# A decoder layer on one core: self-attention maxima joined four heads at a time, and y copied to the cross queries inside the chip

## What was changed

Four heads' maxima of a self unit are now joined at a time, in two matmuls of eight columns, and written by one ScalarE operation of eight rows to four heads; the rows under the keys hold a pattern (`pick`, made by GpSimd, spread by ScalarE) that selects each head's two rows. The first ones rows of the keys are no longer filled by GpSimd, and its fill of `v_one` waits for y. Each of the three parts of y goes from `y2_hi` or `y2_lo` to the cross stack in four DMAs, one per head, with no store and read of `scratch`. The first half of k is issued by ScalarE (`restack` with `act`), and the first v leaves the start for slot -1. PLACES, LAST (order of the last steps) and FILLS are new throughout; of them the lines below are the ones that bear on the text.

```diff
--- before.py
+++ after.py
@@ -51,36 +51,35 @@
...
-    "first q": (0, 0.55), "first k": (0, -2), "first v": (-2, 0.95), "self value 0": (-2, 1.5),
...
-    "cross sums": (-1, 4.4), "self max 0": (-1, 5.1), "self max 1": (-1, 5.4), "self max 2": (-1, 8.55),
-    "self max 3": (0, 1.9), "cross max 0": (-1, 3.45), "cross max 1": (-1, 8.25), "den": (2, 1.45),
...
-    "store2": (4, 9.4), "q2": (0, 8.5), "ctx_hi": (-4, 6.25), "ctx_lo": (-4, 8.3), "ctx_t": (-1, 0.15),
...
+    "v_w": (-1, -1.5), "own v": (-1, -1), "self max 0": (-1, 5.95), "self max 1": (0, 1.65), "xt": (-3, -2),
...
+    "norm2": (4, 5.85), "store2": (4, 2.55), "q2": (-2, 7), "ctx_hi": (-4, 4.4), "ctx_lo": (-4, 8.4),
+    "ctx_t": (-1, -0.45), "k2": (-3, 1.15), "norm3": (3, -0.45), "codes": (3, 3.05), "turn1": (3, 4.9),
...
@@ -117,7 +116,7 @@
                 put(u, points[i], "values", u - 1, i)
             put(u, pace * 4 + PLACES[kind + " sums"][1], "sums", u - 1)
     for un in units:
-        for j in range(un.heads // 2):
+        for j in range(2):
             place(un.u, f"{un.kind} max {j}", "max", un.u, j)
         for name in ("den", "spread"):
             place(un.u, ("cross " if un.kind == "cross" else "") + name, name, un.u)
@@ -126,6 +125,8 @@
         put(PLACES["sign2"][0], PLACES["sign2"][1] + 2 * i, "sign", 1, i)
     for name in ("wo_t", "w1_t", "w2_t"):
         place(0, name, name, 0)
+    place(0, "v_w", "v_w", 0)
+    place(0, "own v", "v", 0)
     for b in range(B):
         if b == 1:
             for name in ("xt", "q", "k"):
@@ -134,7 +135,7 @@
         if b >= 2:
             for name in ("xt", "q", "k", "v"):
                 place(2 * b, name, name, b)
-        for name in ("proj", "norm2", "store2"):
+        for name in ("proj", "norm2"):
             place(2 * b, name, name, b)
 
         put(2 * b + 5, PLACES["q2"][1], "q2", b)
@@ -152,7 +153,7 @@
             slots[NU].append((name, un.u, sum(step[0] == name for step in slots[NU])))
         else:
             slots[NU].append((name, un.u) if name in ("den", "spread", "sums") else (name, un.b, un.c))
-    start = [("q_w", 0), ("k_w", 0), ("xt", 0), ("q", 0), ("k", 0), ("v_w", 0), ("v", 0)]
+    start = [("q_w", 0), ("xt", 0), ("k_w", 0), ("q", 0), ("k", 0)]
     return units, start, slots
 
 
@@ -258,7 +259,8 @@
         late_st = sb("late_st", [P, 2, 2, H2 // 2, C, S], F32R)
         mx = sb("mx", [P, 2, 8, 3])
         mx2 = sb("mx2", [P, 2, 4, 2], F32R)
-        mx_part = sb("mx_part", [P, 2, 8, 2, 2], BF16)
+        mx_part = sb("mx_part", [P, 2, 2, 2, 8], BF16)
+        pick = sb("pick", [P, 4])
         probs = sb("probs", [P, 2, HC * 384])
         summed = sb("summed", [P, 2, 512])
         rec = sb("rec", [P, C, 8])
@@ -365,14 +367,29 @@
 
         def row(un, j):
 
+            if un.kind == "self":
+                return q_own[MAXROW:MAXROW + 8, un.b % 2, 4 * j:4 * j + 4, un.c, :]
             of = slice(2 * j, 2 * j + 2)
-            if un.kind == "self":
-                return q_own[MAXROW:MAXROW + 2, un.b % 2, of, un.c, :]
             return cross("q", un.b)[MAXROW:MAXROW + 1, of, un.c, :]
 
         def prob(un, i):
             w = 384 if un.kind == "self" else 512
             return probs[:, un.u % 2, i * w:(i + 1) * w]
+
+        def restack(eng, b, name, c=None):
+
+            if b >= 2:
+                eng.wait_ge(s["t_full"], units[2 * (b - 2) + 1].end)
+            st, of = {"q": q_own, "k": k_own}[name], slice(0, C) if c is None else c
+            done = s[name + "_first"] if c == 0 else s[name + "_stacked"][b]
+            if name == "q":
+                pieces = (("hi", q_hi, (0, 1, 2)), ("mid", q_mid, (3, 4)), ("lo", q_lo, (5,)))
+            else:
+                pieces = (("hi", k_hi, (0, 3, 5)), ("mid", k_mid, (1, 4)), ("lo", k_lo, (2,)))
+            for part, src, rows in pieces:
+                eng.wait_ge(s[f"{name}_{part}_ready"], b + 1)
+                for g in rows:
+                    eng.dma_start(st[g:MAXROW:SPREAD, b % 2, :, of], src[:, of]).then_inc(done, 16)
 
         block = stack.enter_context(nc.Block())
 
@@ -396,21 +413,6 @@
                     sp.wait_ge(s[ready], b + 1)
                     sp.dma_start(cross("k", b)[g:MAXROW:3].bitcast(F32), part[:, b % 2].bitcast(F32)).then_inc(s["k2_in"][b], 16)
 
-            def restack(b, name, c=None):
-
-                if b >= 2:
-                    sp.wait_ge(s["t_full"], units[2 * (b - 2) + 1].end)
-                st, of = {"q": q_own, "k": k_own}[name], slice(0, C) if c is None else c
-                done = s[name + "_first"] if c == 0 else s[name + "_stacked"][b]
-                if name == "q":
-                    pieces = (("hi", q_hi, (0, 1, 2)), ("mid", q_mid, (3, 4)), ("lo", q_lo, (5,)))
-                else:
-                    pieces = (("hi", k_hi, (0, 3, 5)), ("mid", k_mid, (1, 4)), ("lo", k_lo, (2,)))
-                for part, src, rows in pieces:
-                    sp.wait_ge(s[f"{name}_{part}_ready"], b + 1)
-                    for g in rows:
-                        sp.dma_start(st[g:MAXROW:SPREAD, b % 2, :, of], src[:, of]).then_inc(done, 16)
-
             def cross_ones(b):
 
                 cross_free(sp, b)
@@ -418,23 +420,14 @@
                 sp.dma_start(cross("k", b)[MAXROW:MAXROW + 1].bitcast(F32),
                              cross("k", 0)[MAXROW:MAXROW + 1].bitcast(F32)).then_inc(s["cross_ones_in"], 16)
 
-            def regrouped(b, part, order):
-
-                return scratch[b, part].rearrange("(d h c) f -> " + order, d=R2, c=C)
-
-            def y2_store(b):
-                sp.wait_ge(s["y2_hi_ready"], b + 1)
-                sp.dma_start(regrouped(b, 0, "h d c f"),
-                             y2_hi[:].bitcast(F32)).then_inc(s["y2_out"][b], 16)
-                sp.wait_ge(s["y2_lo_ready"], b + 1)
-                sp.dma_start(regrouped(b, 1, "h d c f"),
-                             y2_lo[:].bitcast(F32)).then_inc(s["y2_out"][b], 16)
-
             def y2_stack(b):
-                sp.wait_ge(s["y2_out"][b], 32)
+
                 cross_free(sp, b)
-                for g, part in enumerate((0, 0, 1)):
-                    sp.dma_start(cross("q", b)[g:MAXROW:3].bitcast(F32), regrouped(b, part, "d h c f")).then_inc(s["q2_in"][b], 16)
+                for g, part, ready in ((0, y2_hi, "y2_hi_ready"), (1, y2_hi, "y2_hi_ready"), (2, y2_lo, "y2_lo_ready")):
+                    sp.wait_ge(s[ready], b + 1)
+                    for h in range(H2 // 2):
+                        sp.dma_start(cross("q", b)[g:MAXROW:3, h].bitcast(F32),
+                                     part[h * R2:(h + 1) * R2].bitcast(F32)).then_inc(s["q2_in"][b], 16)
 
             sp.dma_start(xs[:, 0], x[0].rearrange("(c p) f -> p c f", p=P)).then_inc(x_in[0], 16)
             for i in range(3):
@@ -447,13 +440,13 @@
                          w1.rearrange("(o p) f -> p o f", p=P)).then_inc(s["w1_in"], 16)
             for step in steps_in_order:
                 name, b = step[0], step[1]
-                if name in ("q", "k"):
-                    restack(b, name, 0 if b == 0 else None)
+                if name == "q" or name == "k" and b >= 1:
+                    restack(sp, b, name, 0 if b == 0 else None)
                 if name == "k" and b == 0:
-                    restack(b, "q", 1)
-                    restack(b, "k", 1)
+                    restack(sp, b, "q", 1)
+                    restack(sp, b, "k", 1)
                     sp.wait_ge(s["own_ones_ready"], 1)
-                    sp.dma_start(k_own[MAXROW:MAXROW + 2, 1], k_own[MAXROW:MAXROW + 2, 0]).then_inc(s["own_ones_in"], 16)
+                    sp.dma_start(k_own[MAXROW:MAXROW + 8, 1], k_own[MAXROW:MAXROW + 8, 0]).then_inc(s["own_ones_in"], 16)
                     cross_ones(1)
                 if name == "w1_t":
                     sp.wait_ge(s["sign_done"], 4)
@@ -471,8 +464,6 @@
                         sp.wait_ge(s["b1_split"], 2)
                         for g, part in enumerate((0, 1, 0)):
                             sp.dma_start(b1_st[g:g + 1].bitcast(F32), b1_part[:, part].bitcast(F32)).then_inc(s["b1_st_in"], 16)
-                if name == "store2":
-                    y2_store(b)
                 if name == "q2":
                     y2_stack(b)
                 if name == "k2":
@@ -511,6 +502,11 @@
             pool.wait_ge(s["ident_ready"], 1)
             pool.tensor_copy(identb[:], ident[:])
             pool.tensor_copy(identr[:], ident[:])
+            pool.affine_select(out=pick[:], in_=ones[:, 0:4], compare_op=ALU.is_ge, fill=0.0, base=-MAXROW,
+                               pattern=[[-2, 4]], channel_multiplier=1).then_inc(s["pick_step"], 1)
+            pool.wait_ge(s["pick_step"], 1)
+            pool.affine_select(out=pick[:], in_=pick[:], compare_op=ALU.is_ge, fill=0.0, base=MAXROW + 1,
+                               pattern=[[2, 4]], channel_multiplier=-1).then_inc(s["pick_ready"], 1)
             for c in range(C):
```

(91 more changed lines are left out.)

## The computation

```python
x = x + _L0_attn_ref(_layernorm(x), w_qkv, w_o)          # 16 heads of 16, causal
x = x + _L0_xattn_ref(_layernorm(x), ctx_2048, ctx_2048) # 8 heads over the 256 rows
x = x + _L0_ffn_ref(_layernorm(x), w1, b1, w2, b2)       # 256 -> 1024 -> 256, quantised codes

# self attention: scores = q k^T * HD**-0.5, masked above the diagonal, softmax, times v, times w_o^T
# cross attention: qh = q.reshape(b*8, 32, 256); kh and vh likewise from the context
#   softmax(qh^T kh / sqrt(32)) over the context positions, applied to vh
# bit_linear: rows normalised by their mean square, rounded to 255 levels, times sign(w) * mean|w|, plus bias
```

## Where the time went without the edit

| | before |
|---|---|
| three timed runs | 234.14, 237.14, 233.96 us; median 234.14 |
| the profiled execution, its own time | 234.96 us |
| the profiled execution, its span | 233.2 us |
| busy: PE / PEld / DVE / ACT / POOL | 202.4 / 145.4 / 154.1 / 150.6 / 124.0 us |
| mean granted TensorE clock | 0.963 |
| ScalarE idle until its first copy at 5.96 us | 3.89 us |
| first issue of the q stack / first scores on PE | 17.66 / 26.99 us |
| PE busy, 75 to 100 us | 24.71 us |
| SyncE, last issue of the store of `y2_lo` (L430), second sequence | 114.58 us |
| ScalarE idle before the third context's `ctx_hi` (L804) | 4.93 us |
| 16 matmuls of values, at 105.50 us | 0.79 us |

### One profiled run, no edit

The page is one execution under the profiler, slowest core; times in us unless marked ns, Lnnn a source line. Parts: engine busy times, 40 slices in busy tenths (PEclk is TensorE's granted clock), DMA queues, the critical chain, the costliest instruction groups (busy, mean ns, idle before and its releaser), DMA issues.

```text
span 233.2 us, 5046 instructions
## 1 busy us (share of the span) xinstructions
PE 202.4 (87%) x1800; PEld 145.4 (62%) x1800; DVE 154.1 (66%) x344; ACT 150.6 (65%) x289; POOL 124.0 (53%) x302
## 2 busy tenths in 40 slices
PE   8399599899789999999966987877888998998985
PEld 6188478668567877777754765545554755555664
DVE  2919365654746389667916978987897985772651
ACT  2313644987898658787916635348796979814951
POOL 4940225724743477635612202484586668888881
PEclk9859889999999999999995899999999999999999
DMA  6903434661720064577136656024000000000011
GB/s 167 346 26 79 103 83 118 186 209 49 197 73 3 24 163 110 146 178 178 19 121 174 150 173 184 8 84 138 1 0 1 25 12 14 22 22 4 0 46 48
DMA packets 18637, 21.50 MB, mean 92 GB/s; under 512 B 2434, under 2 KB 15410, under 8 KB 18226
## 3 DMA queue, kind: packets, MB, share of 16 engines
q1 hardware_dynamic: 18612, 21.17, 32.3%
HBM read 8.52 MB, written 3.15 MB: 50 GB/s over the span
## 4 chain that ended last, share of the span: by engine, by line
PE 37%; DVE 20%; POOL 16%; ACT 9%; issue 7%; DMA 5%; SPq 3%; POOLq 0%; DVEq 0%; ACTq 0%
PE ps_g L1065 11%; PE ps_v L1182 5%; PE ps_s L1106 5%; DVE mx L897 5%; PE ps_g L1055 5%; PE ps_t L1133 4%; DVE y L864 4%; POOL sc L540 3%; PE ps_g L1077 3%; DMA ctx_raw<-in_ctx 3%; SPq L412 3%; PE ps_s L1112 2%; ACT probs L726 2%; ACT own_st L732 2%; POOL sc L539 2%
## 5 line engine op out<-in xcount | busy, mean ns | idle before, releaser
L726 ACT ACTIVATE probs<-ps_t 128x384 f32<-128x384 f32 (+1 forms) x96 | 46.4, 531 | 10.9 <-PE ps_t L1133 10.4
L894 DVE TENSOR_REDUCE mx<-ps_s 128x3 f32<-128x384 f32 x64 | 33.0, 551 | 22.0 <-PE ps_s L1112 22.0
L732 ACT ACTIVATE own_st<-ps_g 2x512 bf16<-2x512 f32 x32 | 18.5, 584 | 11.1 <-PE ps_g L1077 10.5
L525 POOL TENSOR_SCALAR_AFFINE_SELECT probs<-probs 128x512 f32<-128x512 f32 x32 | 20.6, 645 | 9.1 <-ACT probs L726 9.1
L1106 PE MATMUL ps_s<-own_st 96*128 96x256 bf16 (+1 forms) x128 | 21.8, 253 | 2.9 <-DMA own_st<-k_lo 2.6
L532 POOL TENSOR_TENSOR rstd<-var_e,root 128x2 f32<-128x2 f32 (+1 forms) x16 | 10.1, 628 | 26.3 <-DVE var_e L859 26.3
L897 DVE TENSOR_REDUCE mx<-ps_s 128x2 fp32r<-128x512 f32 x32 | 21.2, 683 | 1.5 <-PE ps_s L1106 1.3
L600 POOL CAST mx_part<-mx 128x4 bf16<-128x4 f32 x32 | 6.7, 210 | 28.2 <-DVE mx L902 27.4
L1133 PE MATMUL ps_t<-own_st 98*128 98x256 bf16 (+1 forms) x128 | 20.9, 247 | 0.0
L1182 PE MATMUL ps_v<-probs,v_one 128*32 128x256 f32 (+1 forms) x256 | 14.7, 343 | 4.2 <-POOL probs L525 4.2
L1112 PE MATMUL ps_s<-mask,identb 128*128 128x256 bf16 x64 | 18.1, 282 | 0.0
(11 more groups left out here) (147 smaller groups left out, 514.9 us busy)
## 6 DMA issues: line engine op xcount, KB each, us to landing
w_raw<-in_L_ffn_w SPq DMA_DIRECT2D x2, 1024.0 KB, 6.8
early_st<-scratch SPq DMA_DIRECT2D x6, 256.0 KB, 4.2
late_st<-scratch SPq DMA_DIRECT2D x6, 256.0 KB, 3.7
own_st<-k_hi SPq DMA_DIRECT2D x9, 128.0 KB, 2.4
own_st<-q_hi SPq DMA_DIRECT2D x9, 128.0 KB, 2.4
xs<-in_x SPq DMA_DIRECT2D x4, 256.0 KB, 5.6
ctx_raw<-in_ctx SPq DMA_DIRECT2D x8, 128.0 KB, 3.0
scratch<-y_hi SPq DMA_DIRECT2D x4, 256.0 KB
```

Source lines behind the costliest of these rows:

```text
L525: pool.affine_select(out=p, in_=p, compare_op=ALU.is_ge, fill=0.0, base=0, pattern=[[0, 2], [0, C], [1, P]], channel_multiplier=-1).then_i ...
L726: act.activation(prob(un, i), src, ACT.Exp, scale=SCALE1 if un.kind == "self" else SCALE2).then_inc(s["exp_done"], 1)
L732: act.activation(row(un, j), tile[0:2, :].rearrange("p (h t) -> p h t", h=2), ACT.Copy, scale=-1.0).then_inc(gen_free[k % 2], 1)
L894: dve.tensor_reduce(mx[:, un.u % 2, i, :], tile[:, P:512].rearrange("p (n k) -> p n k", n=3), AX.X, ALU.max).then_inc(s["s_free"], 1)
```

## On the chip

Faster: a run takes 7.0% less time than it did.

| | before | after |
|---|---|---|
| timed runs, median (lowest to highest), four each | 234.75 us (233.96 to 237.14) | 218.47 us (217.77 to 220.35) |
| ratio after / before | | 0.9303, 95% interval 0.9209 to 0.9397 |
| the profiled execution, its own time | 234.96 us | 217.98 us |
| the profiled execution, its span | 233.2 us | 216.2 us |
| mean granted TensorE clock | 0.963 | 0.992 |

The kernel is 16.3 us faster. Runs more than 1.5% above the fastest of their kernel are left out of all ratios here, but not of the medians. Columns: start, duration, engine, line, operation, count, idle before and its releaser.

The account below looks back on a forecast made before the run. It took the kernel as bound by a serial chain at the start, nearly full TensorE in the self units, and ScalarE waiting for the third context: 234.1 - 5.5 - 3 - 4 + 0.5 = 222.1 us; predicted 222, 80% range 217 to 228.

Parts of the forecast that it names:

- The start: Up to the first scores: earlier y, ScalarE's pattern write and six issues moved to ScalarE together give 5.5 us.
- the self units: Self-attention: 96 of 128 maximum matmuls go, 5 us of TensorE time; coarser joins wait longer, so 3 us counted.
- the passage: Gap at the third context: without stores its load goes out near 112.5 us, 4 us gained; twelve y issues cost 0.5.
- The first: Start: the own_st fill goes to ScalarE and v_one's waits for y, so y is ready 4.8 us earlier.
- The second part: Start: ScalarE's write of 4,096 elements a row, estimated 3 us, falls mostly in idle time and gives back about 1 us.
- The third part: Start: six of SyncE's twelve issues before the first scores go out from ScalarE beside the others, about 2 us more.
- The 0.5 us for the twelve issues: Twelve issues of y for three, some 7 us of SyncE per part, may hold up a later load, costing 0.5 us.
- The strongest way to no gain: SyncE's twelve issues hold later context loads, the 4 us gap returns, joins eat the TensorE saving; ends at 231 us.

## Afterwards

### Why the prediction was right, and which of its terms were mis-sized

The forecast was 222 us with a range of 217 to 228, faster; measured were 218.47 us, so way and range held. Its three mechanisms were the right ones, but its sum counted 12 us of gain where the runs gave 16.3, one of its steps failed, and it put the new order of all steps at nothing without a reason. The start came out 0.9 us under its term, the self units 3.2 and the passage 2.8 over theirs, and it is the width of the range that held this.

**The main cause** is that three things left the path, each in its own stage. Alone in the kernel before they took the time from 234.9 us to 230.14 (no GpSimd fill beside the first y), 231.44 (y sent without the store) and 230.35 (four heads joined): 4.8, 3.5 and 4.6 us by the medians, ratios of 0.977, 0.983 and 0.980. Together in the old order they gave 222.51 us against 233.73, a ratio of 0.949, where the whole change gave 0.930. The new order of steps alone gave no gain: at best 236.17 us, where the kernel before took 233.35 to 236.25. Beside the three mechanisms it was worth about 3 us: the same kernel in the new order, with SyncE issuing as before, took 218.77 us (ratio 0.937, whose interval still overlaps that of 0.949). That gain lies in the start and the self units, which together ended 2.9 us earlier. Which of the moved steps gives it was not tested.

**The start, forecast 5.5 us, measured 4.6.** The prediction had three parts here, 4.8 less 1 and 2 more, which add up to 5.8 us and not to the 5.5 it counted. The first was right: y was not slow but stood beside the fill. The two writes took 5.57 us beside it and 0.73 us with the fill made to wait, and this alone moved the first transposed scores from 35.7 to 31.5 us. The Trainium skill, in "SBUF — State Buffer", section "SBUF: two separate sides", says that a GpSimd operation and a VectorE one in a two-port mode contend for one shared pair of ports: the one that starts first holds it for its whole instruction, and the other blocks fully. The durations in the trace agree: the first write of y ran 3.68 us beside a fill of 3.51 us, the second 1.89 us beside one of 1.83 us. Which of them came first is not shown (the write is recorded at 5.84 us, the fill at 5.86), nor in which mode the write ran.

The second part, about 1 us given back by ScalarE's write of the pattern, was an estimate: that write took 3.61 us, not 3, ended at 6.58 us, and the copy of the q weights behind it started at 6.60 us where it had started at 5.96, 0.64 us later; what that cost the first scores is not isolated.

The third part failed: "six now go out from ScalarE beside the others ... about 2 us more". While ScalarE issued them (12.93 to 18.28 us) it could not write the weights of v; TensorE, for which the first v now stood ahead of the first scores, waited 3.77 us for them and then made v in 3.46 us at a clock near the lower level. With the same six issues put back on SyncE the weights of v were written at 12.80 instead of 18.33 us, v took 1.89 us, the first scores came 2.2 us earlier and the time was 218.77 us. The last copy of k itself went out only 0.46 us earlier from ScalarE (17.67 against 18.13 us), since one of the six issues took 2.07 us; at the 0.6 us of the others it would have been 1.9 us by an estimate, and the weights of v would still have waited until near 16.9 us. The issues on ScalarE gave nothing.

**The self units, forecast 3 us, measured 6.2.** The prediction worked out 5 us of TensorE time for 96 matmuls at 0.055 us, and then took 2 off for coarser joins and a ScalarE with hardly less to write. That deduction is the mis-sized term. With the join alone the stretch was 5.0 us shorter, PE's busy time 5.8 us less and its idle time only 0.8 us more: on an engine that is busy 77.11 of 81.60 us nearly all that is taken off comes through. The other 1.2 us are not isolated. With all three mechanisms in the old order the self units took 78.5 us, more than the 76.6 with the join alone, while TensorE was 1.67 us longer busy with the same matmuls: a stretch at a granted clock of 0.57 now lay in them and not ahead of them. So the border between start and self units is no sure one. Their common end came at 108.3 us in the old order and, with SyncE issuing in both, at 105.4 in the new.

**The passage to the cross units, forecast 4 less 0.5 us, measured 6.3.** The chain was read rightly: with no store to wait for SyncE issued the third context's load earlier, and ScalarE's wait of 4.93 us for it was gone. But the later issue was only part of that wait. With y sent directly alone the load landed 6.1 us earlier: 2.1 us by its earlier issue and 4.0 because it landed 2.8 us after it instead of 6.8, with the two 256 KB stores of y gone from ahead of it. The term was sized too small because it priced the wait and hardly the clock: behind TensorE's stop of 4.25 us the granted clock was 0.55 from 124.7 to 130.0 us. Of the 6.3 us, 3.65 are idle time of TensorE and 2.65 busy time, 15.35 us in place of 18.00 for nearly the same matmuls.

The 0.5 us for the twelve issues was too little when this was done alone: the load of the fourth context stood behind them until 123.44 us and ScalarE waited 3.23 us for it, so the passage got only 3.2 us shorter (23.0 to 19.8). But with the other two mechanisms the same passage took 17.2 us, still in the old order, and 16.7 with everything; ScalarE's wait for the fourth context was then 1.8 and 1.6 us. With y sent directly alone one of the issues of y took 1.87 us where the others took 0.59, and the fourth load went out 10.24 us behind the third instead of 8.96: 1.28 of the 1.4 us by which that wait was longer. What held this issue is not shown, and there is one trace of each kernel. The other half of the 2.6 us between 19.8 and 17.2, 1.26 us, is TensorE's busy time, and with it goes the clock: granted at 0.85 in the passage before, 0.91 with y sent directly alone, 1.00 in the other two.

**The strongest way to no gain** (231 us: the gap comes back at a later load, the joins eat the saving) was half seen: the gap came back at the fourth load, at 3.23 us with y sent directly alone and at 1.6 us in the whole change, and the joins ate nearly nothing.

### What to carry to other kernels

Read the duration of an operation against that of its like elsewhere in the trace: one that is several times as long (here 5.57 us for 0.73) does not need to be made faster but to be parted from what runs beside it, and a single wait on another engine did it. On the engine that is nearly full, count removed work at its pipelined cost and take little off for it. Price a stop of TensorE also by the granted clock of the stretch behind it (here 2.65 us beside 3.65 of idle time). Moving DMA issues to another engine's queue is no gain in itself: ask what that engine has to write next, and who waits for it. An order of steps that gives nothing alone can be worth something once the stops are gone: test it in both kernels.

### What the runs showed of the hardware that was not expected

Six issues of 64 KB transfers between SBUF tensors held ScalarE's instruction stream for 5.4 us. Five took 0.61 to 0.65 us each and one 2.07 us, and in the same microseconds (between 15.2 and 18.4) one of SyncE's issues took 1.75 us; with all of them on SyncE those of k took 0.60 us each. Single long issues stood in other kernels too, on SyncE alone (1.62 and 1.87 us); what held them is not shown. The twelve for one sequence's y took SyncE 0.59 us each, 7.5 us in all. A 128 KB load from device memory landed 6.8 us after its issue behind two stores of 256 KB, and 2.8 us after it without them. The time of a ScalarE copy went with the elements in a row and hardly with the number of rows: 585 ns for 2 x 512 and 600 ns for 128 x 512, 1,012 ns for 8 x 1024, 3.61 us for 8 x 4096. And a maximum matmul with eight columns of weights took the same 219 ns as one with two (218).
